# A two-layer graph network on one core: layer 1's leaky scores by one VectorE operation, its row scaling on GpSimd, and two steps moved by one slot

## The chip, the cores and the metric

The kernel runs on one core of a Trainium2 chip. The metric is the device time of one execution in microseconds. Before the change it is 554.01 us, the median of three runs.

## What is computed

There are 8 graphs of 1024 nodes with 128 features and a 1024 x 1024 matrix of small integers per graph. Cut to what matters:

```python
h = maximum(layernorm(x), 0)
x = x + softmax(where(adj == k, leaky((h * a_k) @ h.T), NEG), axis=-1) @ h   # layer 0; the kernel's first path holds for adj of 0 and 1
h = maximum(layernorm(x), 0)
hW = h @ W;  s1 = hW @ a1;  s2 = hW @ a2                                     # layer 1
e = leaky(s1[:, None] + s2[None, :])                                         # slope 0.2
att = softmax(where(adj > 0, e, NEG), axis=1)                                # over i, for each column j
x = x + elu(att @ hW)
```

Because layer 1's softmax runs over rows i for each column j, the kernel holds layer 1 transposed: 128 columns j on the partitions, 1024 rows i along the free side.

## The kernel before

A tile is 128 rows of a graph by all 1024 columns, so each graph has T = 8 tiles and there are G = 64. The program is one list of slots n, the same for every engine. In slot n layer 0 works on tile n, and layer 1 on tile v = n - 14 (LAG), so that two graphs are in flight. Each engine has its own order inside a slot, written by hand; semaphores tie the engines together. Work that comes once per graph is put into fixed slots by `graph_at(n, slot)`.

Layer 0, for tile m: `scores` (PE, L973 to L978) makes the scores in ps_score, ACT's `relu0` (L486) and DVE's `top` (L675) make the leaky scores in z with their row maximum, POOL's `below_top` (L416) subtracts, `turn_y` (PE, L951) turns the tile in the next slot, ACT's `exp0` (L492) makes prob_t, `mix` (PE, L991) multiplies it with h into ps_mix, and DVE's `add_mix` (L683 to L688) divides by the total, adds x and takes statistics for the next norm. There is one ps_score, so the scores of the next tile wait for `top` of this one. POOL's `mask` (L391) makes no_edge from adj two slots ahead, and a DMA on SP's queue turns it into mask_t for layer 1.

Layer 1, for tile v: ACT's `relu1` (L500) makes relu(4 s1/5 + 0.8 s2) into a buffer n1, POOL's `leaky1` (L421) adds the row s1/5, DVE's `low` (L698) adds the mask and takes the minimum, ACT's `exp1` (L506) makes the exponentials and their total, DVE's `scale_hw` (L709, L711) inverts the total and scales the 128 x 128 tile of hW by it, and `aggregate` (PE, L1002) adds the product into ps_agg, AGG_BEHIND = 2 slots after `low`.

Once per graph, by slot modulo 8: `turned_h0` (two ACT copies L470 and L471, two DVE operations L623 and L625) in slots 5 and 6, for which PE turns h behind its aggregation; `spread` (L634 to L637) in slots 5, 0 and 2; POOL's `inverse_deviation` (L396, L399) in slots 6, 1 and 3; POOL's `normalise` (four L406 and one L409) in slots 4 and 6, ACT's in slots 4 and 1; four `bn_stats` of the next x in slots 1 and 2 (L794); the turn of h1, its copies and the products with W (L1019) in slot 2; the turn of s1 and its copies in slot 3; a check of four small operations in slot 1 (L651 to L655) and in slot 7 (L662 to L666); elu_sum (L760) in slot 7, y (L810) in slot 0.

The order inside a slot, from slot 15 on: PE does scores(n), turn_y(n-1), aggregate, what the graph needs, mix(n-1), products. DVE does low, top(n), turned_h0, elu_sum, copies, add_mix(n-1), scale_hw, spread, bn_stats, checks, y. POOL does leaky1, mask(n+2), inverse_deviation, below_top(n), normalise. ACT does relu0(n), exp0(n-1), relu1(v+1), turned_h0, exp1(v), and the rest.

After slot 64 only layer 1 is left; there `exp1` and `scale_hw` of consecutive slots follow one another closely. `general` at the end of each engine's program is a second path for other inputs; it doesn't run here.

## Time and profile before

| | |
|---|---|
| runs | 552.73, 554.01, 555.30 us |
| profiled execution | 555.37 us, its span 553.5 us, mean granted clock 0.974 |
| PE busy | 462.2 us (83% of the span) |
| DVE busy | 414.8 us (75%) |
| POOL busy | 400.7 us (72%) |
| ACT busy | 341.6 us (62%) |
| DMA | mean 107 GB/s |

The span is from the first to the last instruction on the chip; the execution's time has 1.9 us around it. Busy time of DVE and POOL includes the time in which an instruction has been issued and waits for a port. PE shows matmuls; they are pipelined, so the start-to-start distance of consecutive groups tells more than the busy time of one.

### The profile page before, as it was taken

How to read it: one execution, taken by the hardware profiler on the slowest of the kernel's cores; microseconds unless marked ns; L12 is line 12 of the kernel's file. 1: busy time of each engine (PE TensorE's matmuls, PEld its weight loads, DVE VectorE, ACT ScalarE, POOL GpSimd, SP SyncE). 2: the span in 40 equal slices, each digit the busy share in tenths (PEclk: the TensorE clock that was granted, in tenths of full speed). 3: DMA queues.
4: the chain of work that ended last, by engine and by line, in shares of the span. 5: the costliest groups of instructions: out<-in, count | busy, mean ns of one | idle time of the engine just before them, and what ended most of it. 6: DMA issues, size and time to landing. Idle time of an engine off the chain costs nothing.

```text
span 553.5 us, 9576 instructions
## 1 busy us (share of the span) xinstructions
PE 462.2 (83%) x3360; PEld 409.8 (74%) x3397; DVE 414.8 (75%) x1150; ACT 341.6 (62%) x474; POOL 400.7 (72%) x329
## 2 busy tenths in 40 slices
PE   0898898699998899889997899889997899855554
PEld 0586786588987798678986798779886798845553
DVE  5354564779678996799579986799679966777873
ACT  2345356676775667666775667756775665755652
POOL 5265655996997689966997689966997668746560
PEclk9999999999998999899999999999999999979878
DMA  8576592474245625565245625564244621010001
GB/s 253 112 172 161 129 206 67 113 194 117 66 114 133 174 59 118 111 174 122 68 114 145 161 58 119 110 190 116 58 114 115 153 40 20 1 39 0 18 22 41
DMA packets 94643, 59.45 MB, mean 107 GB/s; under 512 B 69888, under 2 KB 86400, under 8 KB 94592
## 3 DMA queue, kind: packets, MB, share of 16 engines
q1 hardware_dynamic: 94592, 58.80, 43.5%
q8 instruction: 28, 0.46, 0.4%
q14 instruction: 23, 0.19, 0.1%
HBM read 37.82 MB, written 4.19 MB: 76 GB/s over the span
## 4 chain that ended last, share of the span: by engine, by line
issue 32%; DVE 30%; PE 28%; POOL 4%; ACT 3%; DMA 1%; DVEq 0%; SPq 0%; POOLq 0%
DVE hw_scaled L711 7%; PE ps_agg L1002 7%; PE ps_mix L991 6%; PE ps_turn L951 5%; DVE x L685 2%; DVE y L810 2%; PE ps_turn L1019 2%; DVE found L651 2%; DVE ah_lo L625 2%; PE ps_score L973 2%; DVE h_lo L623 2%; PE ps_score L975 2%; PE ps_score L978 2%; PE ps_score L974 2%; ACT n L506 1%
## 5 line engine op out<-in xcount | busy, mean ns | idle before, releaser
L421 POOL TENSOR_TENSOR n<-n,s_fifth 128x1024 f32<-128x1024 f32 x64 | 156.0, 2438 | 22.7 <-ACT n L500 22.7
L1002 PE MATMUL ps_agg<-hw_scaled,n 128*128 128x128 f32 x1024 | 128.3, 280 | 18.8 <-DVE hw_scaled L711 17.2
L1002 PEld LDWEIGHTS ps_agg<-hw_scaled,n 128*128 128x128 f32 x1024 | 122.4, 196 | 20.5 <-issue 20.5
L416 POOL TENSOR_SCALAR z<-z,top 128x1024 f32<-128x1024 f32 x64 | 72.0, 1125 | 87.9 <-DVE top L675 86.7
L991 PE MATMUL ps_mix<-h,prob_t 128*128 128x129 f32 x1024 | 125.0, 274 | 1.2 <-issue 1.2
L991 PEld LDWEIGHTS ps_mix<-h,prob_t 128*128 128x128 f32 x1024 | 120.2, 191 | 2.5 <-issue 1.4
L698 DVE CUSTOM_DVE_ANT_0 n<-mask_t,n 128x1024 f32<-128x1024 bf16 x64 | 83.1, 1299 | 45.9 <-issue 45.4
L486 ACT ACTIVATE z<-ps_score 128x1024 f32<-128x1024 f32 x57 | 58.4, 1025 | 91.3 <-PE ps_score L978 91.3
L506 ACT ACTIVATE n<-n,low 128x1024 f32<-128x1024 f32 x64 | 73.5, 1148 | 49.1 <-DVE low L698 49.0
L391 POOL TENSOR_SCALAR no_edge<-adj_in 128x1024 bf16<-128x1024 int32 x64 | 87.0, 1360 | 5.4
L675 DVE CUSTOM_DVE_ANT_0 z<-ps_score,z 128x1024 f32<-128x1024 f32 x57 | 69.5, 1219 | 18.6 <-issue 18.6
L492 ACT ACTIVATE prob_t<-ps_turn 128x1024 f32<-128x1024 f32 x64 | 65.3, 1021 | 23.4 <-PE ps_turn L951 23.2
L500 ACT ACTIVATE n<-s_fifth,s 128x1024 f32<-128x1024 f32 x64 | 73.4, 1147 | 0.8 <-PE ps_agg L1002 0.8
L973 PE MATMUL ps_score<-h_hi,ah_hi 128*128 128x512 f32 x114 | 51.5, 452 | 26.4 <-DVE top L675 24.5
L951 PEld LDWEIGHTS ps_turn<-ident,z 128*128 128x128 f32 x512 | 60.2, 143 | 16.8 <-issue 5.4
L951 PE MATMUL ps_turn<-ident,z 128*128 128x128 f32 x512 | 67.3, 275 | 5.9 <-DVE ah_lo L625 3.4
L711 DVE TENSOR_SCALAR hw_scaled<-hw,rinv 128x128 f32<-128x128 f32 x64 | 70.2, 1097 | 2.3
L396 POOL TENSOR_TENSOR rstd<-var_eps,halves 128x4 f32<-128x4 f32 (+1 forms) x25 | 43.8, 1752 | 18.8 <-DVE var_eps L637 18.3
L973 PEld LDWEIGHTS ps_score<-h_hi,ah_hi 128*128 128x128 f32 x114 | 21.8, 191 | 34.4 <-DVE top L675 29.8
L975 PE MATMUL ps_score<-h_hi,ah_lo 128*128 128x512 f32 x114 | 46.1, 405 | 0.0
L974 PE MATMUL ps_score<-h_lo,ah_hi 128*128 128x512 f32 x114 | 45.8, 402 | 0.0
L978 PE MATMUL ps_score<-no_edge,ident_bf 128*128 128x512 bf16 x82 | 28.7, 401 | 2.2
(97 smaller groups left out, 551.6 us busy)
## 6 DMA issues: line engine op xcount, KB each, us to landing
adj_in<-in_adj_dram SPq DMA_DIRECT2D x64, 512.0 KB, 3.8
out_dram<-y SPq DMA_DIRECT2D x16, 256.0 KB, 2.4
x_sb<-in_x_dram SPq DMA_DIRECT2D x7, 512.0 KB, 4.9
mask_t<-no_edge SPq DMA_TRANSPOSE x64, 4.4
x_sb<-in_x_dram SPq DMA_DIRECT2D x2, 256.0 KB, 3.2
a_rel<-in_L_gnn_a_dram SPq DMA_DIRECT2D x4, 0.5 KB, 4.2
w_wide<-in_L_gnn_W_dram SPq DMA_DIRECT2D x1, 64.0 KB, 5.5
a_pair<-in_L_gnn_a_dram SPq DMA_DIRECT2D x2, 0.5 KB, 5.1
```

What stands on the lines that cost most here:

```text
L391: pool.tensor_scalar(no_edge[m % EDGE_RING][:, :], adj_in[m % ADJ_RING][:, :], -1.0, FAR, ALU.add, ALU.mult).then_inc(mask_ready, 1)
L416: pool.tensor_scalar(z[m % Z_RING][:, :], z[m % Z_RING][:, :], -1.0, top0[b % 2][:, t:t + 1], ALU.mult, ALU.add).then_inc(y0_ready, 1)
L421: pool.tensor_tensor(n1[v % N1_RING][:, :], n1[v % N1_RING][:, :], s1_fifth[v // T % 2][:, :], ALU.add).then_inc(leaky1_ready, 1)
L500: nc.scalar.activation(n1[v % N1_RING][:, :], s1_fifth[b % 2][:, :], ACT.Relu, bias=s2_08[b % 2][:, u:u + 1], scale=4.0).then_inc(relu1_re ...
L506: nc.scalar.activation(n1[v % N1_RING][:, :], n1[v % N1_RING][:, :], ACT.Exp, scale=-1.0, bias=low1[b % 2][:, u:u + 1], accum_out=total1[b ...
L675: nc.vector.tensor_tensor_reduce(out=z[m % Z_RING][:, :], in0=scores_bank(m)[:, :], in1=z[m % Z_RING][:, :], scale=1.0, scalar=-3e38, op0= ...
L698: nc.vector.tensor_tensor_reduce(out=n1[v % N1_RING][:, :], in0=mask_t[b % 3][:, u, :], in1=n1[v % N1_RING][:, :], scale=-1.0, scalar=3e38 ...
L711: nc.vector.tensor_scalar(hw_scaled[v % 4][:, :], hw[b % 2][:, u, 0:D], rinv1[:, v % 2:v % 2 + 1], None, ALU.mult).then_inc(scaled_ready, 1)
L951: ins = nc.tensor.transpose(ps_turn[:, c * P:(c + 1) * P], source(c), ident[:, :])
L973: nc.tensor.matmul(out_, a_hi[:, tile], hi[:, cols], start=True, stop=False)
L991: ins = nc.tensor.matmul(ps_mix[:, 0:D + 1], prob_t[m % PT_RING][:, c * P:(c + 1) * P], h[b % 2][:, c, :], start=(c == 0), stop=(c == T - 1))
L1002: ins = nc.tensor.matmul(ps_agg[:, c * P:(c + 1) * P], n1[v % N1_RING][:, c * P:(c + 1) * P], hw_scaled[v % 4][:, :], start=(u == 0 and c ...
```

## The change

For layer 1 the row s1 is kept beside s1/5. DVE makes the leaky scores with one operation, max(s1 + 0.8 s2, s1/5): `relu1` and POOL's `leaky1` are gone. The scaling of hW goes from DVE to POOL, first in its slot, one slot after `exp1`; DVE keeps the reciprocal (`invert_total`), in the slot after `exp1` too. `aggregate` runs one slot behind `low` instead of two, directly after the scaling of that slot; so elu_sum and its check come in slot 6 and y in slot 7 of eight. DVE's `add_mix` runs one slot later, after `leaky1` and before `top`, but for slots 0 and 2 of eight, where it stays. `low` comes after `top`. The buffers n1 are three instead of four, and y is written over elu_sum.

```diff
-AGG_BEHIND = 2
+AGG_BEHIND = 1
-ADJ_RING, EDGE_RING, Z_RING, PT_RING, N1_RING = 3, 4, 3, 2, 4
+ADJ_RING, EDGE_RING, Z_RING, PT_RING, N1_RING = 3, 4, 3, 2, 3
+EARLY_ADD = (0, HW_SLOT % T)
...
+        s1 = [sb(f"s1_{i}", [P, N]) for i in range(2)]
-        y = sb("y", [P, T, D])
...
 @block.gpsimd
-            def leaky1(v):
-                pool.wait_ge(relu1_ready, v + 1)
-                pool.tensor_tensor(n1[v % N1_RING][:, :], n1[v % N1_RING][:, :], s1_fifth[v // T % 2][:, :],
-                                   ALU.add).then_inc(leaky1_ready, 1)
+            def scale_hw(v):
+                b, u = divmod(v, T)
+                pool.wait_ge(rinv1_ready, v + 1)
+                after(pool, agg_done, 2 * (v - 3))
+                if u == 0:
+                    pool.wait_ge(turn_taken, TAKEN["hw", b])
+                    pool.wait_ge(hw_tail_taken, b + 1)
+                pool.tensor_scalar(hw_scaled[v % 4][:, :], hw[b % 2][:, u, 0:D], rinv1[:, v % 2:v % 2 + 1], None,
+                                   ALU.mult).then_inc(scaled_ready, 1)
...
             for n in range(SLOTS):
-                if 0 <= n - LAG < G:
-                    leaky1(n - LAG)
+                if 0 <= n - LAG - 1 < G:
+                    scale_hw(n - LAG - 1)
...
 @block.scalar
-            def relu1(v):
...
-                nc.scalar.activation(n1[v % N1_RING][:, :], s1_fifth[b % 2][:, :], ACT.Relu, bias=s2_08[b % 2][:, u:u + 1],
-                                     scale=4.0).then_inc(relu1_ready, 1)
...
-                if 0 <= v + 1 < G:
-                    relu1(v + 1)
...
-                    turned(("s1", b), s1_fifth[b % 2][:, BANK:N], SLOPE)
+                    act.wait_ge(turn_done, TURNED["s1", b])
+                    nc.scalar.activation(s1[b % 2][:, BANK:N], ps_turn[:, BANK:N], ACT.Copy)
+                    nc.scalar.activation(s1_fifth[b % 2][:, BANK:N], ps_turn[:, BANK:N], ACT.Copy,
+                                         scale=SLOPE).then_inc(turn_taken, 1)
...
 @block.vector
+            def leaky1(v):
+                b, u = divmod(v, T)
+                dve.wait_ge(s2_ready, b + 1)
+                dve.wait_ge(turn_taken, TAKEN["s1", b])
+                after(dve, agg_done, 2 * (v - N1_RING + 1))
+                nc.vector.scalar_tensor_tensor(n1[v % N1_RING][:, :], s1[b % 2][:, :], s2_08[b % 2][:, u:u + 1],
+                                               s1_fifth[b % 2][:, :], ALU.add, ALU.max).then_inc(leaky1_ready, 1)
...
-            def scale_hw(v):
+            def invert_total(v):
                 b, u = divmod(v, T)
                 dve.wait_ge(att_ready, v + 1)
-                after(dve, agg_done, 2 * (v - 3))
-                if u == 0:
-                    dve.wait_ge(turn_taken, TAKEN["hw", b])
+                after(dve, scaled_ready, v - 1)
                 nc.vector.reciprocal(rinv1[:, v % 2:v % 2 + 1], total1[b % 2][:, u:u + 1]).then_inc(rinv1_ready, 1)
-                dve.wait_ge(rinv1_ready, v + 1)
-                nc.vector.tensor_scalar(hw_scaled[v % 4][:, :], hw[b % 2][:, u, 0:D], rinv1[:, v % 2:v % 2 + 1],
-                                        None, ALU.mult).then_inc(scaled_ready, 1)
...
                 if 0 <= v < G:
-                    low(v)
-
-                if n > G + 1 and v - 1 < G:
-                    scale_hw(v - 1)
+                    leaky1(v)
+
+                if 2 <= n <= G and (n - 1) % T not in EARLY_ADD:
+                    add_mix(n - 2)
+                if n <= G and 0 <= v - 1:
+                    invert_total(v - 1)
                 for m in score_tiles(n):
                     top(m)
+                if 0 <= v < G:
+                    low(v)
+                if n > G and v - 1 < G:
+                    invert_total(v - 1)
...
+                    nc.vector.tensor_copy(s1[b % 2][:, 0:BANK], ps_turn[:, 0:BANK])
                     nc.vector.tensor_scalar(s1_fifth[b % 2][:, 0:BANK], ps_turn[:, 0:BANK], SLOPE, None,
                                             ALU.mult).then_inc(turn_taken, 1)
-                if 1 <= n <= G:
+                if 1 <= n <= G and n % T in EARLY_ADD:
                     add_mix(n - 1)
-                if 0 <= v < G and n <= G:
-                    scale_hw(v)
```

## Rows read from the trace of the kernel before

**Rows 1.** Busy time by stretch: a steady graph (count), PEclk, DMA share, GB/s.
```profile
311.00:373.00 62.00, 56.09 (x421) 50.09 (x425) 51.91 (x144) 42.30 (x59) 50.94 (x41) 1.00 0.50 120
```

**Rows 2.** Timeline of PE: aggregations of slots 16, 56 and 64.
```profile
112.39 0.83 PE L1002 MATMUL ps_agg<-hw_scaled,n 128*128 128x128 f32 x6
...
420.39 1.84 PE L1002 MATMUL ps_agg<-hw_scaled,n 128*128 128x128 f32 x15
...
478.13 1.06 PE L1002 MATMUL ps_agg<-hw_scaled,n 128*128 128x128 f32 x8
```

**Rows 3.** Timeline of DVE: its last instruction.
```profile
547.97 0.14 DVE L813 TENSOR_SCALAR other_flag<-ps_mix 1x1 int32<-1x1 f32 x1
```

**Rows 4.** Timeline of PE, slots 36 and 37 (start, length, line, tiles, count).
```profile
264.33 0.48 PE L973 MATMUL ps_score<-h_hi,ah_hi 128*128 128x512 f32 x1
...
267.12 1.95 PE L1002 MATMUL ps_agg<-hw_scaled,n 128*128 128x128 f32 x16
...
268.91 1.95 PE L991 MATMUL ps_mix<-h,prob_t 128*128 128x129 f32 x16
...
270.62 0.48 PE L973 MATMUL ps_score<-h_hi,ah_hi 128*128 128x512 f32 x1
...
275.20 0.60 PE L951 MATMUL ps_turn<-ident,h 128*128 128x128 f32 x4
...
275.63 1.95 PE L991 MATMUL ps_mix<-h,prob_t 128*128 128x129 f32 x16
```

**Rows 5.** Timeline of PE: products of a slot 2 of eight.
```profile
317.28 1.61 PE L1019 MATMUL ps_turn<-w_wide,h_l_t 128*128 128x130 f32 x12 [0.54 <-ACT h_l_t L465]
```

**Rows 6.** Timeline of DVE, slot 38, behind slot 37 (5 of eight).
```profile
275.77 1.22 DVE L698 CUSTOM_DVE_ANT_0 n<-mask_t,n 128x1024 f32<-128x1024 bf16 x1 [3.44 <-issue]
...
278.07 0.69 DVE L623 TENSOR_TENSOR h_lo<-ps_turn,h_hi 128x512 fp32r<-128x512 f32 x1
...
279.33 0.16 DVE L683 RECIPROCAL rinv<-ps_mix 128x1 f32<-128x1 f32 x1
...
280.12 0.15 DVE L709 RECIPROCAL rinv<-total 128x1 f32<-128x1 f32 x1
```

**Rows 7.** Timeline of POOL, slots 36 to 38.
```profile
267.38 2.08 POOL L391 TENSOR_SCALAR no_edge<-adj_in 128x1024 bf16<-128x1024 int32 x1
...
270.94 1.74 POOL L406 TENSOR_SCALAR h<-x_sb,rstd,shift 128x128 f32<-128x128 f32 x4
...
273.35 2.38 POOL L421 TENSOR_TENSOR n<-n,s_fifth 128x1024 f32<-128x1024 f32 x1
...
278.26 1.13 POOL L416 TENSOR_SCALAR z<-z,top 128x1024 f32<-128x1024 f32 x1 [0.37 <-DVE top L675]
...
281.81 1.04 POOL L391 TENSOR_SCALAR no_edge<-adj_in 128x1024 bf16<-128x1024 int32 x1
```

**Rows 8.** The costliest groups: hw_scaled (busy, mean ns, idle before).
```profile
L711 DVE TENSOR_SCALAR hw_scaled<-hw,rinv 128x128 f32<-128x128 f32 x64 | 70.2, 1097 | 2.3
```

**Rows 9.** Timeline of DVE: small work of slot 2, low and its accumulator, a check.
```profile
321.00 0.86 DVE L794 BATCH_NORM_STATS2 stats<-x_sb 128x6 f32<-128x128 f32 x4
...
322.73 1.22 DVE L698 CUSTOM_DVE_ANT_0 n<-mask_t,n 128x1024 f32<-128x1024 bf16 x1
...
323.88 0.08 DVE L698 DVE_READ_ACCUMULATOR2_ANT low<- 128x1 f32 x1
...
360.36 0.17 DVE L665 TENSOR_TENSOR other<-other,found 128x8 f32<-128x8 f32 x1
```

**Rows 10.** Timeline around y in a slot 0 of eight, DVE and POOL.
```profile
366.74 2.12 DVE L810 SCALAR_TENSOR_TENSOR y<-elu_sum,elu_exp 128x512 f32<-128x512 f32 x2
366.81 1.51 POOL L391 TENSOR_SCALAR no_edge<-adj_in 128x1024 bf16<-128x1024 int32 x1
```

**Rows 11.** Timeline of ACT, slot 37: second copy of turned_h0.
```profile
276.33 0.68 ACT L471 ACTIVATE ah_hi<-ps_turn,a_fifth 128x512 fp32r<-128x512 f32 x1
```

**Rows 12.** Timeline of PE: scores of slot 16 behind top of slot 15.
```profile
109.58 0.50 PE L973 MATMUL ps_score<-h_hi,ah_hi 128*128 128x512 f32 x1 [1.43 <-DVE top L675]
```

More of the change, by code:

```diff
@@ L211, in gat_kernel @@
         s2_ready = sem("s2_ready")
-        relu1_ready = sem("relu1_ready")
         leaky1_ready = sem("leaky1_ready")
@@ L263, in gat_kernel @@
         START = 1
-        gx, gx1, gh, gh_t, gy = x_sb[0], x1[0], h[0][:, :, 0:D], h1_t, y
-        gah_t = n1
+        gx, gx1, gh, gh_t, gy = x_sb[0], x1[0], h[0][:, :, 0:D], h1_t, x1[1]
+        gah_t = [*n1, s1[0]]
         is_rel = adj_in[2]
@@ L338, in _ @@
                         sp.wait_ge(y_ready, 2 * b + half + 1)
-                        sp.dma_start(out_v[b][:, tiles, :], y[:, tiles, :]).then_inc(out_stored[half], 16)
+                        sp.dma_start(out_v[b][:, tiles, :], elu_sum[:, tiles, :]).then_inc(out_stored[half], 16)
             for half in range(2):
@@ L461, in _, with turned @@
         def _(act):
-            def turned(what, out_, scale=1.0):
+            def turned(what, out_):
                 act.wait_ge(turn_done, TURNED[what])
-                nc.scalar.activation(out_, ps_turn[:, BANK:N], ACT.Copy, scale=scale).then_inc(turn_taken, 1)
+                nc.scalar.activation(out_, ps_turn[:, BANK:N], ACT.Copy).then_inc(turn_taken, 1)
             def turned_h0(b, half):
@@ L493, in exp0 @@
                                      scale=-1.0).then_inc(prob_ready, 1)
-            def relu1(v):
-                b, u = divmod(v, T)
-                act.wait_ge(s2_ready, b + 1)
-                act.wait_ge(turn_taken, TAKEN["s1", b])
-                after(act, agg_done, 2 * (v - N1_RING + 1))
-                nc.scalar.activation(n1[v % N1_RING][:, :], s1_fifth[b % 2][:, :], ACT.Relu, bias=s2_08[b % 2][:, u:u + 1],
-                                     scale=4.0).then_inc(relu1_ready, 1)
             def exp1(v):
@@ L759, in _ @@
                         dve.wait_ge(elu_neg_ready, 2 * elu + half + 1)
+                        after(dve, out_stored[half], 16 * elu)
                         nc.vector.scalar_tensor_tensor(elu_sum[:, tiles, :], ps_agg[:, half * BANK:(half + 1) * BANK],
@@ L808, in _ @@
                         dve.wait_ge(elu_sum_ready, 2 * b + half + 1)
-                        after(dve, out_stored[half], 16 * b)
-                        nc.vector.scalar_tensor_tensor(y[:, tiles, :], elu_sum[:, tiles, :], -1.0, elu_exp[:, tiles, :],
+                        nc.vector.scalar_tensor_tensor(elu_sum[:, tiles, :], elu_sum[:, tiles, :], -1.0, elu_exp[:, tiles, :],
                                                        ALU.add, ALU.add).then_inc(y_ready, 1)
```

## The prediction

> **What bounds the kernel now.** I read the busy times by stretch first. In a steady graph PE works 56.1 of 62.0 us, DVE 51.9, POOL 50.9 [rows 1]: no engine is full, so order decides. The starts of aggregations give the pace: from slot 16 to slot 56 it takes 308.0 us, 61.6 us a graph, from slot 56 to 64 57.7 us (the last graph has no next one to prepare), and 69.9 us from slot 64 to the last instruction [rows 2, 3]. Below, "slot r" is a slot whose number leaves r modulo 8, and A is the start of its aggregation on PE.
>
> Left alone, PE needs 6.29 us a slot: 2.79 from scores to aggregation, 1.79 for that, 1.71 for the mix [rows 4]. Per graph come two half turns of 0.43 (275.20 to 275.63), two full ones of twice that and the products, of which twelve of sixteen take 1.61 and all about 1.8 [rows 4, 5]: about 54.8 us. The other 6.8 us a graph are waits. They are seen where DVE stands idle 3.44 us before low, in slot 5: POOL normalised for 2.41 us, then did its 2.4 us add of leaky1, and only then low, top and the next scores could run [rows 6, 7]. A second price is the lock between POOL and DVE. The mask takes 1.04 us alone and 2.08 beside low [rows 7]; hw_scaled takes 1.10 us on average for 128 columns [rows 8], most of it waiting until POOL's add is over.
>
> **The change, part by part.** POOL loses 64 adds of 2.4 us [rows 7] and gets 64 scalings. The nearest row is normalise, 1.74 for four of the same size [rows 7]: 0.45 each; ends 0.3 and 0.6. ACT loses 64 relus, which were done ahead (they wait for nothing that is late), and gets a copy of half a row per graph: nothing. DVE loses hw_scaled (1.10 each with its lock wait) and gets leaky1, a 128x1024 operation with two SBUF inputs. No such row exists. The nearest is low, of that size and with two SBUF inputs, at 1.15 from start to start (322.73 to 323.88; busy 1.22) [rows 9]; the other end is POOL's 2.4 for the same sum. I take 1.15. DVE also gets a PSUM copy of 512 columns per graph, 0.6 by h_lo of the same width (278.07, with the next one the 1.26 to 279.33 [rows 6]); each half of elu_sum and of y is put at 0.6 as well, 1.2 in all. The larger buffers cost no time: the ring of three n1 waits for an aggregation two slots back. Removing y from its own buffer and one slot of ELU delay change only where 3.3 us of DVE work stand: elu_sum and its check in slot 6 (with turned_h0), y in slot 7.
>
> DVE's work changes little; its order is what matters. Aggregation now takes the scaled rows of the slot before, and inside a slot they come late: leaky1, add_mix, the reciprocal, then POOL's scaling, then PE. From the end of DVE's small work of a slot to the next A it is 1.15 (leaky1) + 0.79 (add_mix, 279.33 to 280.12 [rows 6]) + 0.84 (reciprocal 0.15, scaling 0.45, two hand-overs of 0.12: h_lo starts at 278.07, as top's last 0.08 begin, and below_top, which waits for top, at 278.26 [rows 6, 7]) = 2.78 us. From A on, DVE's next chain is: the reciprocal ended at A-0.7, top ends A+0.55, scaling and mask (0.45, then 1.04) hold the lock to A+0.93, low ends A+2.08. The rest differs by slot. From A of a slot to A of the next:
> - slot 7: below_top (1.1 [rows 7]) waits behind low and gets the lock next [rows 10], to A+3.15; y 1.2, then 2.78: **7.2**.
> - slot 0: add_mix stands late here and needs the mix, which ends A+3.5; add 0.8, spread 0.6 and 2.0 (2.78 without the add): **7.0**.
> - slot 1: four bn_stats 0.86, four check operations of 0.2 (0.17 busy [rows 9]), 0.6 of lock wait beside below_top: A+4.5, and 2.78: **7.3**.
> - slot 2: mix and products end A+6.2; copy 0.4, bn_stats and spread 1.73 [rows 9], 2.0: **10.4**. PE alone would need 9.0.
> - slot 3: PE alone, **7.16**.
> - slot 4: POOL's bound: top ends A+1.55, low A+2.75, below_top 1.1, leaky1 takes the lock 1.15, normalise 2.41, scaling 0.45: **8.0**.
> - slot 5: turned_h0 waits for its turn behind the aggregation and for two ACT copies: A+1.79, then 1.81 (275.20 to 277.01 [rows 4, 11]) = A+3.6; two subtractions 1.26 [rows 6], spread of half a graph 0.57, 2.78: **8.25**.
> - slot 6: the same to A+4.9, elu_sum 1.2, check 0.8, lock 0.2 to 0.5 beside normalise, 2.78: **9.9**.
>
> The sum is 65.2 us a graph. Now it is 61.6, so five graphs give 326.0 - 308.0 = +18.0. In the last one slots 4 and 5 fall back to 6.29, slot 6 to 7.6, slots 1 and 2 to 6.3 and 9.0, with 7.2, 7.0 and 7.16 for the others: 56.8 against 57.7, -0.9. At the start, slot 15's scores wait 1.43 us for top behind POOL's add [rows 12]; that goes. DVE is free there at about 103.1; leaky1, add, reciprocal, top, low with a wait for the mask, leaky1, add and 0.84 then make it 110.8 for A of slot 16 instead of 112.4: -1.6.
>
> The tail, from A of slot 64: late add and spread to 5.0. Slots 65 and 66: scaling stands ahead of rstd on POOL, so shift is ready at 9.7, ACT normalises to 11.35, exp 12.7, copy 13.3, products 15.1, copies 15.65. Slot 67: leaky1, low, reciprocal 2.55; the turn of s1 is behind the aggregation, and its copies end 22.4. Slots 68 to 70 at 2.6 to 3.05 (leaky1 1.2, low 1.15, reciprocal 0.2, every second time 0.45 for the scaling in between): 31.2; elu 4.6: 35.75; slot 71 with y 4.15: 39.9; slots 72 to 77 6.15 a pair, less the last wait: 57.7. Exp, scaling and aggregation end 61.95, elu and the flag 2.45 more: 64.4 against 69.9, -5.5. What is won there is POOL's add of 2.4 us ahead of low and DVE's wait behind it; what is lost is that leaky1 now takes DVE's time. Slots below 14 have no layer 1; add_mix a slot later still comes before the mix that needs it: 0.
>
> In all +18.0 - 0.9 - 1.6 - 5.5 = +10.0 on the profiled execution's 555.4: 565.4. That execution is 1.4 above the median of three (554.0), so by the median **564**.
>
> **A rule on the new operation's price.** Low's row gives 1.15 from start to start. The Trainium skill (VectorE: DVE Perf Modes, the section on the TRN2 errata) states for an fp32 operation with two tensors (N+151)/0.96 ns, 1224 here. By that rule as an estimate a graph is 8 x 0.07 = 0.6 us longer, and the whole about 3.5 us; low's row has 1.22 only as busy time, with the next operation started 0.07 sooner.
>
> **The lock.** Who gets it decides slots 4, 7 and 1. The first half of y started at 366.74, a mask issued at 366.81 took 1.51 against 1.04 alone, and the two halves together took 2.12: the waiting POOL operation went between two DVE operations in a row [rows 10]. I walk with that.
>
> **Rivals.** (1) DVE keeps the lock through consecutive operations, and the mask fits beside top. Then slots 7 and 1 lose 1.1 and 0.6 and the mask's 0.38 in slots 1, 6 and 7: 62.4 a graph, +4.0 - 8.0 = -4.0: 550. Against: the two rows of the lock [rows 10]; for: they are two cases. (2) **Faster**: the excesses do not add. An aggregation that is late also delays the next scores, and if DVE has caught up by then, two neighbouring slots pay once. I see this only between slots 3 and 4; were it so for the pairs 0/1, 2/3, 4/5 and 6/7, with the waits for turn and mix covered, a graph would take 54.8 + 5.0 = 59.8: -9.0 - 8.0 = -17: 537. It decides at slot 5: if A to A there is under 7 us, this holds. For it speaks that the 3.44 us stalls are really gone; against, that turned_h0, elu_sum and the late add wait for PE work behind the aggregation itself. (3) Slower still: PE idles 10 us a graph instead of 6.8, and its granted clock, 1.00 in the steady graphs [rows 1], falls. 5% less over the 35 us of PE work that lie in this chain is 1.8 us a graph: 573. (4) The change not doing what it says: leaky1 taken off POOL, but POOL still decides, because scaling stands in its queue behind normalise and rstd. This is in my slots 4 and 65; if it holds in slots 5 and 7 as well, 0.5 to 1 us a graph, inside the range.
>
> **How the numbers follow.** My walk, 560 to 569: 0.52, with (4) in it and 0.02 of it below 557. Rival 1: 0.20, spread over 547 to 557. Rival 2: 0.14. Rival 3: 0.14. The range leaves out rival 2 and the far ends of the others, and holds the period from 62.4 to 66.5 us (5 x 1.3 = 6.5 above my walk, where every small operation meets POOL) with some us for the tail: 549 to 575. A measurement of this kernel can tell about 0.5%, 2.8 us. Faster by more: rival 2 and half of rival 1, 0.24. Within: the other half and that 0.02, 0.12. Slower by more: 0.64.
>
> **What the changed profile would show.** Right: leaky1 on DVE at 1.2 us where nothing blocks it; POOL's busy time down by about 120 us; aggregations that wait for the scaling ("ps_agg waits for POOL hw_scaled") in most steady slots, most after slots 2 and 6; below_top at 2.2 us, behind low; 65 us from an aggregation to the one eight slots on; slot 6 the longest after slot 2. The tail is 5 us shorter. Wrong: if aggregations follow the turn of y at once in most slots; if the period is under 62 us; if leaky1 takes well over 1.3 us on average, which would be another price and not another order; if granted clock in steady graphs is below 0.97.

## The result, and the profile after

The changed kernel takes **590.3 us**, the median of four runs (588.31 to 593.55), against 554.59 us for the kernel before on the same chip: ratio 1.0655, 95% interval [1.0595, 1.0715]. It is slower by 36 us. The prediction had 564.0 and a range from 549 to 575. The profiled execution took 589.02 us, 33.65 more than that of before.

From the profile's page of the changed kernel, busy times and the costliest groups (busy us, mean ns of one, idle before it and what ended that):

```profile
span 587.2 us, 9648 instructions
PE 470.1 (80%) x3397; PEld 415.7 (71%) x3397; DVE 428.4 (73%) x1158; ACT 281.1 (48%) x418; POOL 313.2 (53%) x329
L1010 PE MATMUL ps_agg<-hw_scaled,n 128*128 128x128 f32 x1024 | 138.7, 294 | 84.2 <-POOL hw_scaled L427 65.9
L427 POOL TENSOR_SCALAR hw_scaled<-hw,rinv 128x128 f32<-128x128 f32 x64 | 43.1, 674 | 189.4 <-DVE rinv L715 184.7
L417 POOL TENSOR_SCALAR z<-z,top 128x1024 f32<-128x1024 f32 x64 | 108.9, 1702 | 56.0 <-DVE top L674 54.1
L706 DVE CUSTOM_DVE_ANT_0 n<-mask_t,n 128x1024 f32<-128x1024 bf16 x64 | 96.3, 1505 | 0.5
L695 DVE SCALAR_TENSOR_TENSOR n<-s,s,s_fifth 128x1024 f32<-128x1024 f32 x64 | 87.8, 1372 | 8.0 <-PE ps_agg L1010 7.5
```

No engine is full, and each has a smaller share of the span than before. POOL is relieved (313.2 us instead of 400.7), and nothing came of it: PE waits 65.9 us for `hw_scaled` in front of aggregations, and POOL in turn waits 184.7 us for the reciprocal `rinv`. That is the wait that the change put in: in the kernel before, PE waited 17.2 us for `hw_scaled`, all of it after slot 64; here it is 34.8 us before slot 64 and 31.1 from there on.

PE's aggregations through one graph, from slot 0 of eight to slot 7 (start, length, and idle time before):

```profile
314.35 2.02 PE L1010 MATMUL ps_agg<-hw_scaled,n 128*128 128x128 f32 x16 [0.52 <-POOL hw_scaled L427]
321.88 2.02 PE L1010 MATMUL ps_agg<-hw_scaled,n 128*128 128x128 f32 x16 [1.02 <-POOL hw_scaled L427]
329.26 2.02 PE L1010 MATMUL ps_agg<-hw_scaled,n 128*128 128x128 f32 x16 [0.86 <-POOL hw_scaled L427]
340.04 2.02 PE L1010 MATMUL ps_agg<-hw_scaled,n 128*128 128x128 f32 x16 [1.62 <-POOL hw_scaled L427]
347.26 1.95 PE L1010 MATMUL ps_agg<-hw_scaled,n 128*128 128x128 f32 x16
355.12 2.02 PE L1010 MATMUL ps_agg<-hw_scaled,n 128*128 128x128 f32 x16 [1.41 <-POOL hw_scaled L427]
363.63 2.02 PE L1010 MATMUL ps_agg<-hw_scaled,n 128*128 128x128 f32 x16 [1.56 <-POOL hw_scaled L427]
374.00 3.65 PE L1010 MATMUL ps_agg<-hw_scaled,n 128*128 128x128 f32 x16 [3.40 <-issue]
```

Seven of the eight wait (the last one, put down to "issue", also starts 0.1 us behind the end of its scaling, which ran from 373.29 to 373.90), and the next slot 0 starts at 381.98: 67.6 us for this graph. From slot 16 (112.63) to slot 56 (449.51) it is 336.9 us, 67.4 a graph; before it was 61.6 [rows 2]. The chain ahead of one of these starts, in the timeline of DVE, POOL and PE for slot 6:

```profile
360.65 1.28 DVE L695 SCALAR_TENSOR_TENSOR n<-s,s,s_fifth 128x1024 f32<-128x1024 f32 x1
361.85 0.16 DVE L682 RECIPROCAL rinv<-ps_mix 128x1 f32<-128x1 f32 x1
362.64 0.15 DVE L715 RECIPROCAL rinv<-total 128x1 f32<-128x1 f32 x1
362.89 0.60 POOL L427 TENSOR_SCALAR hw_scaled<-hw,rinv 128x128 f32<-128x128 f32 x1 [4.73 <-DVE rinv L715]
363.63 2.02 PE L1010 MATMUL ps_agg<-hw_scaled,n 128*128 128x128 f32 x16 [1.56 <-POOL hw_scaled L427]
363.87 1.82 DVE L706 CUSTOM_DVE_ANT_0 n<-mask_t,n 128x1024 f32<-128x1024 bf16 x1
```

`leaky1` takes 1.20 from start to start and `add_mix` 0.79. From the reciprocal's start to the aggregation it is 0.99: 0.25 to POOL, 0.60 for the scaling, 0.14 to PE. `exp1`, whose total it inverts, had ended at 359.92, 2.7 us ahead; the reciprocal only stood behind other work of DVE.

**Where the 33.65 us lie**, from the starts of aggregations and the last instruction (581.74 and 0.14 after it):

| stretch | before | after | difference | forecast |
|---|---|---|---|---|
| up to slot 16 | 112.4 | 112.6 | +0.2 | -1.6 |
| slots 16 to 56 | 308.0 | 336.9 | +28.9 | +18.0 |
| slots 56 to 64 | 57.7 | 58.3 | +0.6 | -0.9 |
| slot 64 to the end | 70.0 | 74.0 | +4.0 | -5.5 |

For this execution the forecast was 565.4 us. It missed by 23.7 us, 10.9 of them in the steady graphs and 9.5 in the tail.

### The profile page after: what moved, and what is told of

It reads as the page before. It is cut to its first block, busy times and chain, and to the rows that moved or that the text cites. A ratio compares the mean times of both kernels' runs of the same rounds, so it can differ in the third digit from the quotient of the medians.

```text
span 587.2 us, 9648 instructions
## 1 busy us (share of the span) xinstructions
PE 470.1 (80%) x3397; PEld 415.7 (71%) x3397; DVE 428.4 (73%) x1158; ACT 281.1 (48%) x418; POOL 313.2 (53%) x329
## 4 chain that ended last, share of the span: by engine, by line
issue 44%; POOL 31%; PE 13%; DVE 8%; DMA 1%; ACT 1%; POOLq 0%; DVEq 0%
POOL z L417 11%; POOL hw_scaled L427 6%; PE ps_agg L1010 5%; POOL rstd L397 4%; POOL no_edge L392 4%; PE ps_mix L999 4%; POOL h L407 3%; PE ps_turn L959 2%; DVE n L695 2%; POOL h_l L407 1%; DMA x_sb<-in_x_dram 1%; DVE x L684 1%; DVE ah_lo L624 1%; DVE h L727 1%; DVE h_lo L622 1%
## 5 line engine op out<-in xcount | busy, mean ns | idle before, releaser
L1010 PE MATMUL ps_agg<-hw_scaled,n 128*128 128x128 f32 x1024 | 138.7, 294 | 84.2 <-POOL hw_scaled L427 65.9
L1010 PEld LDWEIGHTS ps_agg<-hw_scaled,n 128*128 128x128 f32 x1024 | 129.8, 206 | 93.5 <-issue 75.7
L427 POOL TENSOR_SCALAR hw_scaled<-hw,rinv 128x128 f32<-128x128 f32 x64 | 43.1, 674 | 189.4 <-DVE rinv L715 184.7
L417 POOL TENSOR_SCALAR z<-z,top 128x1024 f32<-128x1024 f32 x64 | 108.9, 1702 | 56.0 <-DVE top L674 54.1
L706 DVE CUSTOM_DVE_ANT_0 n<-mask_t,n 128x1024 f32<-128x1024 bf16 x64 | 96.3, 1505 | 0.5
L492 ACT ACTIVATE z<-ps_score 128x1024 f32<-128x1024 f32 x57 | 58.4, 1024 | 79.5 <-PE ps_score L986 79.4
L695 DVE SCALAR_TENSOR_TENSOR n<-s,s,s_fifth 128x1024 f32<-128x1024 f32 x64 | 87.8, 1372 | 8.0 <-PE ps_agg L1010 7.5
L392 POOL TENSOR_SCALAR no_edge<-adj_in 128x1024 bf16<-128x1024 int32 x64 | 66.9, 1045 | 5.4
L986 PE MATMUL ps_score<-no_edge,ident_bf 128*128 128x512 bf16 x114 | 35.0, 389 | 0.0
L476 ACT ACTIVATE h_hi<-ps_turn 128x512 fp32r<-128x512 f32 x16 | 9.6, 597 | 37.0 <-PE ps_turn L959 37.0
L622 DVE TENSOR_TENSOR h_lo<-ps_turn,h_hi 128x512 fp32r<-128x512 f32 x16 | 11.0, 691 | 21.6 <-ACT ah_hi L477 21.6
```

Source lines behind the costliest of these rows:

```text
L392: pool.tensor_scalar(no_edge[m % EDGE_RING][:, :], adj_in[m % ADJ_RING][:, :], -1.0, FAR, ALU.add, ALU.mult).then_inc(mask_ready, 1)
L417: pool.tensor_scalar(z[m % Z_RING][:, :], z[m % Z_RING][:, :], -1.0, top0[b % 2][:, t:t + 1], ALU.mult, ALU.add).then_inc(y0_ready, 1)
L427: pool.tensor_scalar(hw_scaled[v % 4][:, :], hw[b % 2][:, u, 0:D], rinv1[:, v % 2:v % 2 + 1], None, ALU.mult).then_inc(scaled_ready, 1)
L695: nc.vector.scalar_tensor_tensor(n1[v % N1_RING][:, :], s1[b % 2][:, :], s2_08[b % 2][:, u:u + 1], s1_fifth[b % 2][:, :], ALU.add, ALU.max ...
L706: nc.vector.tensor_tensor_reduce(out=n1[v % N1_RING][:, :], in0=mask_t[b % 3][:, u, :], in1=n1[v % N1_RING][:, :], scale=-1.0, scalar=3e38 ...
L1010: ins = nc.tensor.matmul(ps_agg[:, c * P:(c + 1) * P], n1[v % N1_RING][:, c * P:(c + 1) * P], hw_scaled[v % 4][:, :], start=(u == 0 and c ...
```

## The experiments

Two starting points are used: the changed kernel with one thing undone or added, and the kernel before with parts of the change alone. Ratios are against the kernel before, run beside each (553.15, 554.66 and 554.98 us in the three groups of runs).

### Undoing one part of the change

**Aggregation two slots behind again.**

```diff
-AGG_BEHIND = 1
+AGG_BEHIND = 2
```

> The changed kernel with one number put back: the aggregation runs two slots behind low again, everything else as changed. Theory (order): the loss comes from aggregations that wait in their own slot for leaky1, add_mix, the reciprocal and POOL's scaling, 84 us of PE idle time in all. With a slot in between that wait goes (under 10 us), the period of a steady graph falls from 67.4 us to 56 to 59, and the whole to 535 to 555 us. Rival (work): leaky1 and its lock waits simply cost DVE more than hw_scaled did; then aggregations no longer wait but scores wait for top instead, and the time stays over 575 us.

Measured: 544.09 us, ratio 0.9844 [0.9799, 0.9890]. One constant is worth 46 us, and without it the change is a gain. PE's wait for `hw_scaled` falls from 65.9 us to 16.5, and none of it is left before slot 64; there PE now waits 18.2 us for `below_top` instead. By stretches, the changed kernel has 35.2 us more up to slot 56, 1.8 from there to slot 64, and 9.2 from slot 64 to the end: the distance between `low` and its aggregation decides in the tail as well. The constant moves one thing more: with it, elu_sum and its check come back from slot 6 to slot 7. What that is worth in this kernel no run shows by itself; in a kernel further down (aggregation one behind, with little else changed) its place in slot 6 costs time.

**The reciprocal ahead of leaky1 and add_mix.**

```diff
                 elu = graph_at(n, ELU_SLOT)
+                if n <= G and 0 <= v - 1:
+                    invert_total(v - 1)
                 if 0 <= v < G:
                     leaky1(v)
...
-                if n <= G and 0 <= v - 1:
-                    invert_total(v - 1)
```

> The changed kernel with the reciprocal of the slot before put ahead of leaky1 and add_mix on DVE; nothing else. Theory (order): it takes 1.95 us out of the path from DVE's small work to the aggregation, so waits for hw_scaled fall to under 25 us, and the time to 550 to 565 us; slots 5 and 6, whose small work waits for PE behind the aggregation, stay the longest. Rival (work): DVE's sum is the same, so 583 us or more.

Measured: 563.02 us, ratio 1.0179 [1.0140, 1.0219]; 27 us of the 36 come back. The time lies where the theory of order put it, but the wait for the scaling did not fall as far as expected:

```profile
PE ps_agg L1010 <- POOL hw_scaled L427: 47.8, 33, 6.4
```

Under 25 us had been expected. 27.1 of the 47.8 us lie after slot 64, where this edit changes nothing, as the condition `n <= G` shows. The other 20.7 us lie in the slots where the reciprocal still stands behind work of the slot before it (elu_sum, spread, the turned copies), so one slot is too little there.

**Scaling back on DVE, behind the reciprocal.**

```diff
@@ vector, invert_total
                 nc.vector.reciprocal(rinv1[:, v % 2:v % 2 + 1], total1[b % 2][:, u:u + 1]).then_inc(rinv1_ready, 1)
+                dve.wait_ge(rinv1_ready, v + 1)
+                nc.vector.tensor_scalar(hw_scaled[v % 4][:, :], hw[b % 2][:, u, 0:D], rinv1[:, v % 2:v % 2 + 1],
+                                        None, ALU.mult).then_inc(scaled_ready, 1)
```

(POOL's `scale_hw` goes; DVE takes over its waits.)

> The changed kernel with hw's scaling back on DVE, directly behind the reciprocal; the rest as changed. Theory (the hop to POOL is a term of the path): reciprocal's start to aggregation takes 0.99 us by way of POOL (0.25 to POOL, 0.60 there, 0.14 to PE) and about 0.6 this way (0.2 + 0.29 + 0.14), and slot 4 loses POOL's normalise from its path (1.5 us): 4 to 5 us a graph and 1 to 3 in the tail, 558 to 572 us. Rival (DVE is full, what it takes over it loses): 585 us or more.

Measured: 567.55 us, ratio 1.0227 [1.0198, 1.0256]. 23 us come back, 3.3 us a graph among them. The timeline of DVE and PE in this kernel, slot 6 of eight, shows the shorter hop:

```profile
351.09 0.14 DVE L705 RECIPROCAL rinv<-total 128x1 f32<-128x1 f32 x1
351.27 0.29 DVE L707 TENSOR_SCALAR hw_scaled<-hw,rinv 128x128 f32<-128x128 f32 x1
351.70 2.02 PE L1003 MATMUL ps_agg<-hw_scaled,n 128*128 128x128 f32 x16 [1.17 <-DVE hw_scaled L707]
```

0.61 us from reciprocal to aggregation instead of 0.99. The aggregations of slots 4 and 5 are now 6.29 us apart instead of 7.86: POOL's normalise is out of the path, as nothing that PE waits for stands behind it.

**The mask ahead of the scaling on POOL.**

```diff
             for n in range(SLOTS):
-                if 0 <= n - LAG - 1 < G:
-                    scale_hw(n - LAG - 1)
                 if n + MASK_AHEAD < G:
                     mask(n + MASK_AHEAD)
+                if 0 <= n - LAG - 1 < G:
+                    scale_hw(n - LAG - 1)
```

> The changed kernel with POOL's mask ahead of its scaling in each slot. POOL stands idle 185 us waiting for the reciprocal with the mask behind it; when the scaling is done the mask takes the lock and low waits 0.6 to 0.7 us in most slots. Theory (locks matter by their place): low's mean falls from 1505 to about 1250 ns, the period by 2.5 to 4 us, the time to 566 to 578 us. Rival: low has slack before exp1 and the next leaky1, so under 3 us are gained.

Measured: 607.12 us, ratio 1.0953 [1.0904, 1.1001]: both theories were wrong. What the edit was to win it did win, as `low` fell from 1505 to 1244 ns on average. But the timeline of POOL and PE has in slot 5 of eight:

```profile
363.86 1.04 POOL L392 TENSOR_SCALAR no_edge<-adj_in 128x1024 bf16<-128x1024 int32 x1
365.00 1.44 POOL L427 TENSOR_SCALAR hw_scaled<-hw,rinv 128x128 f32<-128x128 f32 x1
366.59 2.60 PE L1010 MATMUL ps_agg<-hw_scaled,n 128*128 128x128 f32 x16 [3.50 <-POOL hw_scaled L427]
369.84 2.64 PE L999 MATMUL ps_mix<-h,prob_t 128*128 128x129 f32 x16
```

The mask stands behind normalise, so here it isn't early; the scaling behind it then meets `low` (issued 364.47) and takes 1.44 us instead of 0.60. The aggregation comes 4.2 us after the reciprocal (362.39). After 3.50 us without work PE's next products take 2.60 and 2.64 us instead of 1.95. From slot 4 to slot 5 it is 9.95 us instead of 7.86, and a graph takes 70.1 us instead of 67.4.

**PE kept at work, steady graphs and tail.** Two kernels add products of the identity into ps_mask, whose result nothing uses.

```diff
             def aggregate(v):
+                n = v + LAG + AGG_BEHIND
+                for _ in range(8 if n > G else 16 if n % T == 7 else 0):
+                    nc.tensor.matmul(ps_mask[:, 0:2 * P].bitcast(F32), ident[:, :], ident[:, :], start=True, stop=True)
                 pe.wait_ge(att_ready, v + 1)
```

> The changed kernel with matmuls into an unused bank where PE waits longest: 16 of 128x128 ahead of the aggregation in slots 7 of eight, 8 in every slot after 64. Their results are not used. Theory (clock): the aggregations that took 2.7 to 3.6 us for 16 matmuls instead of 2.0 ran at the lower clock because PE had stood idle; kept busy they take 2.0, which gives 1 to 1.5 us in each of five graphs and 4 to 8 us in the tail: 574 to 582 us against 590. Rival (the clock does not matter, all waits are DVE's): 587 to 593 us.

Measured: 598.44 us, ratio 1.0783 [1.0765, 1.0801]: the expectation failed, in the tail. There eight of these products are as long as an aggregation, and PE needs 3.57 us a slot by itself, more than the chain of most slots. The steady graphs do answer. A window over one graph of this kernel, from the aggregation of a slot 7 to the next (length; busy time of PE, weight load, DVE, ACT, POOL; granted clock; DMA share and GB/s):

```profile
309.26:375.90 66.64, 59.26 (x452) 53.38 (x456) 54.32 (x144) 34.53 (x52) 40.38 (x40) 1.00 0.49 112
```

and two such windows of the changed kernel, the first behind an aggregation of 3.65 us, the second behind one that happened to take 2.02:

```profile
374.00:441.54 67.54, 57.67 (x425) 51.39 (x425) 54.34 (x144) 34.54 (x52) 40.44 (x41) 0.97 0.46 110
307.31:374.00 66.69, 56.30 (x425) 49.81 (x425) 54.37 (x144) 34.53 (x52) 40.41 (x41) 1.00 0.43 111
```

The window of the kernel with the products ends 0.06 us ahead of the next aggregation, so its graph takes 66.70 us. With a granted clock of 1.00 a graph takes 66.7 us in both kernels, with 0.97 it takes 67.5. So the clock costs 0.87 us a graph, in four of the five (their slot 7 has 3.35, 2.71, 3.65 and 3.06 us for 16 matmuls): 3.5 us in all.

The second kernel adds three such products ahead of each aggregation of the tail alone.

> The changed kernel with three unused 128x128 matmuls (0.7 us) ahead of each aggregation after slot 64 alone; eight of them were as long as an aggregation and set the tail's pace themselves (3.57 us a slot). Theory (clock): the tail's aggregations that took 2.7 to 2.9 us come down to 1.8 to 2.0 in most slots and leaky1's waits for them shrink: 582 to 587 us. Rival: PE falls to the lower clock in spite of it, or the tail is DVE's: 588 to 594 us.

Measured: 590.98 us, ratio 1.0667 [1.0640, 1.0694]: no gain; the rival was right. Its timeline of PE shows the products done at once and the wait still there, and the clock low behind it:

```profile
525.20 0.83 PE L1006 MATMUL ps_mask<-ident 128*128 128x128 f32 x6
529.21 3.56 PE L1012 MATMUL ps_agg<-hw_scaled,n 128*128 128x128 f32 x16 [3.18 <-POOL hw_scaled L427]
```

What a kept clock would give back in the tail stays open: neither filler measures it.

**A fourth n1 buffer in the tail.** From tile 52 on, a free buffer of adj joins the ring.

```diff
+WIDE_FROM = 52
+def n1_index(v):
+    return v % N1_RING if v < WIDE_FROM else (v - WIDE_FROM + WIDE_FROM % N1_RING) % (N1_RING + 1)
...
+        n1_all = [*n1, adj_in[0][:, :].bitcast(F32)]
...
-                after(dve, agg_done, 2 * (v - N1_RING + 1))
+                after(dve, agg_done, 2 * n1_user_before(v))
```

> The changed kernel with a fourth n1 buffer from tile 52 on (a buffer of adj that is no longer needed). Theory (ring): leaky1's four waits for an aggregation, 7.5 us in the tail, go, and since they alternate with waits elsewhere some 5 us of them reach the end: 583 to 587 us. Rival (the waits only move, as aggregations at the lower clock set the pace of 3.3 us a slot): 588 us or more.

Measured: 585.61 us, ratio 1.0548 [1.0531, 1.0566], 4.7 us less than the changed kernel. In the changed kernel DVE's waits in the tail begin with this line, and with four buffers it is not there:

```profile
DVE n L695 <- PE ps_agg L1010: 7.5, 4, 3.1
```

### One part of the change alone

**leaky1 on DVE, all else as before.** To the kernel before: `relu1` and POOL's `leaky1` go, s1 is kept beside s1/5, y is written over elu_sum, n1 has three buffers, and DVE does

```diff
@@ vector
                 if 0 <= v < G:
+                    leaky1(v)
                     low(v)
```

with the body of `leaky1` as in the change. The scaling stays on DVE, aggregation two slots behind, add_mix and low where they were.

> The kernel before with leaky1 alone moved to one DVE operation directly ahead of low (three n1, y in place); scaling stays on DVE, the aggregation two slots behind, the mix's add where it was, low ahead of top. Theory (order): the operation itself does no harm, since POOL's 2.4 us adds no longer stand ahead of low and no longer hold the lock: 538 to 556 us. Rival (work): DVE becomes the bound and the time is over 565 us.

Measured: **519.99 us, ratio 0.9385 [0.9358, 0.9413]**, below all that was expected. This is the fastest version of the study: 34 us under the kernel before, 70 under the changed one. The window over one of its graphs and its costliest operations of DVE:

```profile
247.84:304.67 56.83, 55.41 (x426) 49.84 (x425) 52.22 (x152) 34.62 (x53) 33.54 (x33) 1.00 0.62 131
```

```profile
L682 DVE SCALAR_TENSOR_TENSOR n<-s,s,s_fifth 128x1024 f32<-128x1024 f32 x64 | 82.1, 1283 | 0.8 <-issue 0.2
L693 DVE CUSTOM_DVE_ANT_0 n<-mask_t,n 128x1024 f32<-128x1024 bf16 x64 | 80.2, 1253 | 2.4
L706 DVE TENSOR_SCALAR hw_scaled<-hw,rinv 128x128 f32<-128x128 f32 x64 | 26.6, 416 | 2.3
```

`low` of DVE and the first scores of PE in the kernel before, and these scores here:

```profile
L698 DVE CUSTOM_DVE_ANT_0 n<-mask_t,n 128x1024 f32<-128x1024 bf16 x64 | 83.1, 1299 | 45.9 <-issue 45.4
L973 PE MATMUL ps_score<-h_hi,ah_hi 128*128 128x512 f32 x114 | 51.5, 452 | 26.4 <-DVE top L675 24.5
L970 PE MATMUL ps_score<-h_hi,ah_hi 128*128 128x512 f32 x114 | 50.6, 444 | 8.8 <-DVE top L661 7.4
```

PE works 55.4 of 56.8 us: now it is full, and the 54.8 us that it needs by itself are nearly reached. DVE got an operation of 82.1 us in all and is busy only 9.5 us longer (424.3 against 414.8), as its scaling fell from 1097 ns [rows 8] to 416, which is 43.6 us in all, and small operations shrank as well: most of what they had waited for at the lock was POOL's add. DVE's idle time ahead of `low`, 3.44 us in one slot before [rows 6] and 45.9 in the whole kernel, is 2.4 in the whole kernel, and PE's wait for `top` falls from 24.5 us to 7.4. Here aggregations wait for the scaling 8.1 us, all after slot 64.

**The other parts, each added to that kernel.**

The scaling on POOL, first in the slot after `exp1` (aggregation two behind):

```diff
@@ gpsimd
             for n in range(SLOTS):
+                if 0 <= n - LAG - 1 < G:
+                    scale_hw(n - LAG - 1)
@@ vector
-                    scale_hw(v)
+                    invert_total(v)
```

> The kernel with leaky1 alone on DVE (520 us), and hw's scaling on POOL, first in the next slot; the reciprocal stays where hw_scaled stood, the aggregation two slots behind. Theory (order): the scaling has a whole slot of slack, so its place costs nothing: 516 to 526 us. Rival (the lock): POOL's small operation waits for leaky1 and low, the mask behind it comes later and blocks low: over 530 us.

Measured: 523.86 us, ratio 0.9455 [0.9436, 0.9475]. With a slot of slack the hop costs 4 us, not 23.

Aggregation one behind (`AGG_BEHIND = 1`, nothing else; the scaling is on DVE at the end of its own slot):

> The kernel with leaky1 alone on DVE (520 us) and the aggregation one slot behind; scaling stays on DVE at the end of the slot before. Theory: what hurt in the change is not that the aggregation is one behind, but that everything from leaky1 to the scaling stands in the same slot ahead of it. Here the rows are scaled a slot earlier, so no steady aggregation waits more than 1 us, and a slot of the tail is saved: 512 to 520 us. Rival (one behind is too close in any order): waits for hw_scaled of over 15 us and 530 us or more.

Measured: 540.05 us, ratio 0.9730 [0.9703, 0.9758]. The first theory had thought that with the scaling in its own slot one behind is free. It costs 20 us, in the rival's range. In the waits of this kernel stands

```profile
PE ps_agg L999 <- DVE hw_scaled L706: 24.4, 12, 5.5
```

All of these 24.4 us lie after slot 64, where it takes 8.6 us more to the end. A graph takes 58.7 us instead of 56.6 (the means from slot 16 to 56), 10.7 us in five graphs, and here the theory's own step held: no aggregation waits more than 0.8 us. What costs time there is that the constant also puts elu_sum and its check into slot 6, behind the work of `turned_h0`. The timeline from slot 6 on, DVE and then PE:

```profile
218.34 1.28 DVE L757 SCALAR_TENSOR_TENSOR elu_sum<-ps_agg,x 128x512 f32<-128x512 f32 x2
221.04 0.95 DVE L649 SCALAR_TENSOR_TENSOR found<-low,found 128x8 f32<-128x8 f32 x1
222.42 1.28 DVE L682 SCALAR_TENSOR_TENSOR n<-s,s,s_fifth 128x1024 f32<-128x1024 f32 x1
226.19 0.51 PE L970 MATMUL ps_score<-h_hi,ah_hi 128*128 128x512 f32 x1 [1.34 <-DVE top L661]
```

`leaky1` of slot 7 starts only behind them, and the next scores wait for the late `top`. The two steps from slot 6 to slot 0 take 15.6 us instead of 13.0, the other six together 0.6 less. So the rival's reason, aggregations that wait for the scaling, holds for the tail alone.

`low` behind `top`:

```diff
                     leaky1(v)
-                    low(v)
                 for m in score_tiles(n):
                     top(m)
+                if 0 <= v < G:
+                    low(v)
```

> The kernel with leaky1 alone on DVE (520 us), with low put behind top, as the change has it. Theory (order): exp1 starts 1.2 us later and the scaling at the slot's end waits for it; POOL's below_top now meets low at the lock. 523 to 545 us, with below_top's mean up from 1.13 to over 1.6 us. Rival: top comes 1.2 us sooner and with it the next scores, so the time falls below 518 us.

Measured: 526.39 us, ratio 0.9482 [0.9466, 0.9498]: 6 us lost, as the theory had it. POOL's `below_top` waits for `top` and now meets `low`:

```profile
L416 POOL TENSOR_SCALAR z<-z,top 128x1024 f32<-128x1024 f32 x64 | 110.9, 1733 | 120.4 <-DVE top L661 118.3
```

With `low` ahead of `top` it takes 1127 ns on average. The time is lost by the theory's other step, though: from slot 2 to slot 3 it is 11.7 us instead of 9.1, and there PE waits for ACT, in the line

```profile
303.92 1.61 PE L1017 MATMUL ps_turn<-w_wide,h_l_t 128*128 128x130 f32 x12 [1.44 <-ACT h_l_t L458]
```

ACT's copy of the turned h1 stands behind `exp1` in ACT's queue, and `exp1` started at 302.15, when `low` had ended.

`add_mix` one slot later, ahead of `top`:

```diff
                     low(v)
+                if 2 <= n <= G and (n - 1) % T not in EARLY_ADD:
+                    add_mix(n - 2)
...
-                if 1 <= n <= G:
+                if 1 <= n <= G and n % T in EARLY_ADD:
                     add_mix(n - 1)
```

> The kernel with leaky1 alone on DVE (520 us), and add_mix one slot later, behind leaky1 and low and ahead of top, but for slots 0 and 2 of eight. Theory: DVE no longer waits for the mix (14 us in 17 waits there), but top comes 0.8 us later in its slot and with it the next scores; PE is all but full, so 517 to 525 us. Rival (the later add delays norms and turns): over 528 us.

Measured: 535.62 us, ratio 0.9644 [0.9620, 0.9668]: 16 us lost, where 517 to 525 us had been expected; the time is in the rival's range. PE waits for `top` less than in the kernel that this one starts from (4.4 us against 7.4). The new wait is another:

```profile
L992 PE MATMUL ps_mix<-h,prob_t 128*128 128x129 f32 x1024 | 128.0, 278 | 13.5 <-DVE x L673 12.0
```

There is one ps_mix, and the mix of the next tile can't start before the late add has read it. A graph takes 58.7 us instead of 56.6. How much of the 16 us this wait brings, and how much the later norms and turns that the rival named, stays open.

**The parts add up.** 520.0 + 3.9 (scaling on POOL) + 6.4 (low behind top) + 15.6 (late add) = 545.9, and the changed kernel with aggregation two behind measured 544.1, its four runs between 542.8 and 547.7. Only the last part does not add: one behind costs 20 us where the scaling is ready at the end of its slot, and 46 where the reciprocal stands behind `leaky1` and the add of the next slot and POOL must still scale.

## Why the prediction was right and wrong

The direction was right, and so was its reason, the aggregation that waits in its own slot. Two terms of the sum failed. The steady graphs were forecast at +18.0 us and measured +28.9: the right chain, mis-sized. The tail was forecast at -5.5 and measured +4.0: there the walk had PE's order and the ring of n1 wrong, and left the clock out.

**What bounds the kernel: right, and not used.** That order decides, and that POOL's add ahead of `low` and its lock cost most of the 6.8 us of waits, is what the first part alone shows: 5.0 us a graph come back (61.6 to 56.6) with the add gone from POOL and everything else in its old order. The prediction knew this and did not price it alone.

**The price of leaky1: nearly right.** 1.15 from start to start was taken; it is 1.20 where nothing blocks it (its mean busy time is 1.37 us, as it waits at the lock in some slots). The Trainium skill (VectorE: DVE Perf Modes, the section on the TRN2 errata) gives 1.224 us by its formula, and this agrees better than low's row. By the difference of 0.05 in 64 slots, an estimate, it is worth some 3 us of the 24.

**The scaling's price: mis-sized.** Taken at 0.45 with hand-overs of 0.12, the hop from reciprocal to aggregation was 0.84; it is 0.99. That is in the chain of seven of eight slots, about 1 us a graph. POOL's busy time fell by 87.5 us, not 120, for that and because `below_top`, 1.13 us in [rows 7], grew to 1.70 on average, 36.9 us in all.

**The chains slot by slot: right in kind, low in sum.** From A to A, forecast and the graph shown above:

| slot | 7 to 0 | 0 to 1 | 1 to 2 | 2 to 3 | 3 to 4 | 4 to 5 | 5 to 6 | 6 to 7 | sum |
|---|---|---|---|---|---|---|---|---|---|
| forecast | 7.2 | 7.0 | 7.3 | 10.4 | 7.16 | 8.0 | 8.25 | 9.9 | 65.2 |
| measured | 7.98 | 7.53 | 7.38 | 10.78 | 7.22 | 7.86 | 8.51 | 10.37 | 67.6 |

In slot 5, for one, `h_lo` starts at A+3.70 (3.6 forecast), leaky1 at A+5.53 (5.43), and the rest is 1.20, 0.79 and 0.99. The largest miss, in slot 7, is **rival 3**, the clock, which the walk left out: PE stood idle 3.40 us, then the aggregation took 3.65 us for 16 matmuls (near twice 1.95, so mostly at 1.2 GHz instead of 2.4), and from there PE alone set the next start: 3.49 to the mix, 1.70 for it, 2.79 for scores and turn, 7.98 in all, at a mean granted clock of 0.79. DVE's own chain was on time (reciprocal of the add at A+5.48, forecast 5.5). With the clock up the same step takes 7.04 (307.31 to 314.35), under the forecast. What rival 3 priced at 1.8 us a graph is 0.87 where it happens. Together the 3.5 us of the clock, the hop (0.15 in seven slots of five graphs) and leaky1 (0.05 in forty slots) make some 10.8 us of the 10.9, an estimate from these rows; slot by slot the surplus does not follow it so neatly.

**The lock: right, and rival 1 refuted.** The waiting POOL operation gets in between two DVE operations in a row, in the timeline of the changed kernel's slot 4:

```profile
348.81 1.22 DVE L706 CUSTOM_DVE_ANT_0 n<-mask_t,n 128x1024 f32<-128x1024 bf16 x1
348.99 2.03 POOL L417 TENSOR_SCALAR z<-z,top 128x1024 f32<-128x1024 f32 x1 [1.26 <-DVE top L674]
349.95 2.13 DVE L695 SCALAR_TENSOR_TENSOR n<-s,s,s_fifth 128x1024 f32<-128x1024 f32 x1
```

`below_top` waits for `low` and runs, then `leaky1` waits for it and runs; each has 1.1 to 1.3 us of its own [rows 7]. The two halves of y take 2.12 us again, as in [rows 10]. The Trainium skill (SBUF — State Buffer, section "Who interferes with whom") says that a DVE instruction with two SBUF inputs contends with a GpSimd instruction that reads SBUF, and calls the pair of ports "an exclusive lock"; the trace agrees: `low` ends at 350.03, `below_top` at 351.02 and `leaky1` at 352.08, one after another. **Rival 2** (excesses fall together) would have had under 7 us from slot 5; it is 8.5.

**The start: wrong by 1.8.** Slot 15's wait [rows 12] for POOL's add went, and DVE's chain began at 103.28 as forecast (103.1), but the walk followed DVE alone. PE needs 6.29 us from one aggregation to the next; slot 15's starts at 106.26, so slot 16's can't start before 112.55, and starts at 112.63. DVE's chain was late by itself too: its second `leaky1` there waited at the lock and took 2.13 us, and its reciprocal came at 111.08, which with the hop of 0.99 is 112.07 instead of 110.8.

**The tail: wrong in kind.** The forecast was 5.5 us shorter; it is 4.0 longer. Three terms were wrong. First, the walk sent the turn of h1 to PE as soon as ACT had normalised, at A+11.4. But with aggregation one behind, the aggregations of slots 65 and 66 stand ahead of it in PE's queue:

```profile
516.66 5.79 PE L1010 MATMUL ps_agg<-hw_scaled,n 128*128 128x128 f32 x32 [4.99 <-POOL hw_scaled L427]
522.28 1.04 PE L959 MATMUL ps_turn<-ident,h_l 128*128 128x128 f32 x8
524.00 1.61 PE L1027 MATMUL ps_turn<-w_wide,h_l_t 128*128 128x130 f32 x12 [0.69 <-ACT h_l_t L471]
...
529.91 2.71 PE L1010 MATMUL ps_agg<-hw_scaled,n 128*128 128x128 f32 x16 [3.85 <-POOL hw_scaled L427]
532.41 1.91 PE L959 MATMUL ps_turn<-ident,hw 128*128 128x128 f32 x8
```

A is 507.85, so the turn starts at A+14.4 and the products end 3 us late. Second, the clock: 32 matmuls take 5.79 us at the lower clock after a wait of 4.99, 16 take 2.71, and the turn of s1 (eight in 1.91 instead of 1.04) is behind them; the copies of s1 end at A+26.9 instead of 22.4. The granted clock from 510 to 583 is 0.83, and it was 0.87 over the tail of before. Third, the ring: "costs no time" was wrong. It was argued from the steady graphs, and in the tail, where slots are 2.6 to 3 us, `leaky1` waits 7.5 us for an aggregation; a fourth buffer wins 4.7. So the reciprocal of slot 70 ends at A+38.0 (31.2 forecast), elu and its check end at 42.9 (35.75) and the six last slots at 66.6 (57.7).

**The range.** It was built on terms of 0.1 to 0.3 us about one walk and gave the tail "some us". Nearly every term that was mis-sized erred to the same side (the step from slot 4 to 5 did not, by 0.14 us), since each wait was priced as if what stands before it ran at its best. The rivals were kept apart although two of them (the clock, POOL's place in the chain) come with the walk.

## What to carry to other kernels

Taking an operation off an engine that shares a lock can be worth far more than its own time; but see each part of a change alone before they are put together. Here one part brings 34 us, and the four others take all of it and 36 us more.

A value that crosses engines should have a slot of slack. With its producer at the end of its own slot, one behind cost next to no wait in the steady graphs (0.8 us once a graph), but 24.4 us of waits in the last slots; with the producer in the next slot it cost waits in both. And look at what else a constant of the schedule moves: here elu_sum and its check went with it, into a slot in which DVE also has `turned_h0`. When a walk ends with PE waiting as long as here (3.4 us in slot 7), price the next products at the lower clock and check what stands ahead of each instruction in PE's queue.

## What the runs showed of the hardware

- A one-operation scaling of 128x128 fp32 by a per-partition value takes 0.60 us on POOL and 0.29 on DVE where nothing blocks either; the hand-overs were 0.25 us from DVE to POOL and 0.14 from POOL to PE.
- After 3.2 to 5 us without work, PE's next 16 matmuls mostly took 2.6 to 3.7 us instead of 1.95 to 2.02, and not always the same for the same wait: behind 3.40 to 3.42 us, in slot 7 of five graphs, 3.35, 2.71, 2.02, 3.65 and 3.06. The loss is steadier than these numbers: from the start of the aggregation to the end of the mix behind it, it was 5.20, 5.21, 3.56, 5.19 and 5.20 us. So in four graphs it was 1.64 us, spread differently over the two, and in one nothing. Work done just ahead of the wait did not prevent it (0.83 us of products, a wait of 3.18, then 3.56 for 16).
- The next operation of DVE starts 1.20 us after leaky1 does, which has two SBUF inputs and 1024 fp32 columns, 0.08 before leaky1's own busy time ends.
